# A graph network's relation weights: from one-hot counting to running sums along the sorted edges

## The edit

A new stage `weigh_relations` ahead of the alignment has the sorted edges in 128 runs of 1,662 columns. For each of the 8 relations it takes a mask of the edges of that relation, a running sum forward and one backward that start anew at each change of destination, and adds both: the count of an edge's (destination, relation), whose reciprocal is stored as an array over the edges. What a node has in the neighbouring partitions is carried in by two short scans across the partitions. The alignment gathers this array as a fifth one and turns it; the first convolution then runs the same `gather_pass` as the second. `count_relations` and `relation_pass` go away. The degree comes from a column of ones behind the 64 message columns, so the accumulator is 65 wide in the message pass.

```diff
+def weigh_relations(nc, mem, dram):
+    ctx = ExitStack()
+    W = EDGE_COLS
+    with ctx:
+        sb = lambda name, shape, dt=F32: ctx.enter_context(nc.sbuf_tensor(f"norm_{name}", shape, dt))
+        dst_i = sb("dst_i", [P, W], I32)
+        typ_i = sb("typ_i", [P, W], I32)
+        dst_f = sb("dst_f", [P, W])
+        typ_f = sb("typ_f", [P, W])
+        beside_i = sb("beside_i", [P, 4], I32)
+        beside = sb("beside", [P, 4])
+        same = sb("same", [P, W + 1])
+        in_end = sb("in_end", [P, 2, W])
+        mask = sb("mask", [P, W])
+        before, behind = in_end[:, 0, :], in_end[:, 1, :]
+        total = sb("total", [P, W])
+        ends = sb("ends", [P, 4, R])
+        whole = sb("whole", [P, 1])
+        across = sb("across", [R, 4 * P])
+        run = sb("run", [R, 2, P + 1])
+        carried = sb("carried", [P, 2 * R])
+        ends_ps = ctx.enter_context(nc.psum_tensor("norm_ends_ps", [R, 4 * P], F32))
+        carried_ps = ctx.enter_context(nc.psum_tensor("norm_carried_ps", [P, 512], F32))
+        sem = mem.sems
+        loaded, chain, counted, turned, stored = sem["load"], sem["dve_chain"], sem["dve_done"], sem["pe_done"], sem["store"]
+        cleared = sem["made"]
+        runs = lambda name: dram[name][0:EDGES_P].rearrange("(p c) -> p c", p=P)
+        block = ctx.enter_context(nc.Block())
+        @block.sync
+        def _(sp):
+            sp.dma_start(dst_i[:, :], runs("dst")).then_inc(loaded.sem, 16)
+            sp.dma_start(typ_i[:, :], runs("typ")).then_inc(loaded.sem, 16)
+            sp.wait_ge(cleared.sem, cleared.at(1))
+            sp.dma_start(beside_i[1:P, 0:2], runs("dst")[0:P - 1, W - 2:W]).then_inc(loaded.sem, 16)
+            sp.dma_start(beside_i[0:P - 1, 2:4], runs("dst")[1:P, 0:2]).then_inc(loaded.sem, 16)
+            sp.wait_ge(counted.sem, counted.at(3))
+            sp.dma_start(dram["norm"].rearrange("(p c) -> p c", p=P), total[:, :]).then_inc(stored.sem, 16)
+            sp.wait_ge(stored.sem, stored.at(16))
+        @block.tensor
+        def _(pe):
+            pe.wait_ge(counted.sem, counted.at(1))
+            for a in range(4):
+                ins = nc.tensor.transpose(ends_ps[:, a * P:(a + 1) * P], ends[:, a, :], mem.ident[:, :])
+            ins.then_inc(turned.sem, 1)
+            pe.wait_ge(counted.sem, counted.at(2))
+            nc.tensor.transpose(carried_ps[:, 0:R], run[:, 0, 0:P], mem.ident[0:R, 0:R])
+            nc.tensor.transpose(carried_ps[:, R:2 * R], run[:, 1, 1:P + 1], mem.ident[0:R, 0:R]).then_inc(turned.sem, 1)
+        @block.vector
+        def _(dve):
+            link = Links(chain)
+            nc.vector.memset(beside_i[:, :], -1).then_inc(cleared.sem, 1)
+            nc.vector.memset(run[:, :, :], 0.0).then_inc(*link.next())
+            dve.wait_ge(loaded.sem, loaded.at(64))
+            nc.vector.tensor_copy(dst_f[:, :], dst_i[:, :]).then_inc(*link.next())
+            nc.vector.tensor_copy(typ_f[:, :], typ_i[:, :]).then_inc(*link.next())
+            nc.vector.tensor_copy(beside[:, :], beside_i[:, :]).then_inc(*link.next())
+            dve.wait_ge(*link.done())
+            nc.vector.tensor_tensor(same[:, 1:W], dst_f[:, 1:W], dst_f[:, 0:W - 1], ALU.is_equal).then_inc(*link.next())
+            nc.vector.tensor_tensor(same[:, 0:1], dst_f[:, 0:1], beside[:, 1:2], ALU.is_equal).then_inc(*link.next())
+            nc.vector.tensor_tensor(same[:, W:W + 1], dst_f[:, W - 1:W], beside[:, 2:3], ALU.is_equal).then_inc(*link.next())
+            nc.vector.tensor_tensor(whole[:, :], dst_f[:, 0:1], dst_f[:, W - 1:W], ALU.is_equal).then_inc(*link.next())
+            nc.vector.tensor_scalar(mask[:, :], typ_f[:, :], 1.0, None, ALU.add).then_inc(*link.next())
+            dve.wait_ge(*link.done())
+            for side, edge in ((0, W - 1), (1, 0)):
+                nc.vector.scalar_tensor_tensor(in_end[:, side, :], dst_f[:, :], dst_f[:, edge:edge + 1], mask[:, :],
+                                               ALU.is_equal, ALU.mult).then_inc(*link.next())
+            nc.vector.tensor_tensor(ends[:, 2, :], bc(whole[:, 0], 1, R), bc(same[:, 0], 1, R), ALU.mult).then_inc(*link.next())
+            nc.vector.tensor_tensor(ends[:, 3, :], bc(whole[:, 0], 1, R), bc(same[:, W], 1, R), ALU.mult).then_inc(*link.next())
+            dve.wait_ge(*link.done())
+            for side in range(2):
+                for r in range(R):
+                    nc.vector.tensor_scalar(mask[:, :], in_end[:, side, :], float(r + 1), None, ALU.is_equal, ALU.add,
+                                            accum_out=ends[:, side, r:r + 1]).then_inc(*link.next())
+                    dve.wait_ge(*link.done())
+            dve.sem_inc(counted.sem, 1)
+            dve.wait_ge(turned.sem, turned.at(1))
+            nc.vector.tensor_copy(across[:, :], ends_ps[:, :]).then_inc(*link.next())
+            dve.wait_ge(*link.done())
+            nc.vector.tensor_tensor_scan(run[:, 0, 1:P + 1], across[:, 2 * P:3 * P], across[:, 0:P], 0.0, ALU.mult,
+                                         ALU.add).then_inc(*link.next())
+            nc.vector.tensor_tensor_scan(run[:, 1, P - 1::-1], across[:, 4 * P - 1:3 * P - 1:-1], across[:, 2 * P - 1:P - 1:-1], 0.0,
+                                         ALU.mult, ALU.add).then_inc(*link.next())
+            dve.wait_ge(*link.done())
+            dve.sem_inc(counted.sem, 1)
+            dve.wait_ge(turned.sem, turned.at(2))
+            nc.vector.tensor_copy(carried[:, :], carried_ps[:, 0:2 * R]).then_inc(*link.next())
+            nc.vector.memset(total[:, :], -1.0).then_inc(*link.next())
+            dve.wait_ge(*link.done())
+            for r in range(R):
+                nc.vector.tensor_scalar(mask[:, :], typ_f[:, :], float(r), None, ALU.is_equal).then_inc(*link.next())
+                dve.wait_ge(*link.done())
+                nc.vector.tensor_tensor_scan(before, same[:, 0:W], mask[:, :], carried[:, r:r + 1], ALU.mult,
+                                             ALU.add).then_inc(*link.next())
+                nc.vector.tensor_tensor_scan(in_end[:, 1, ::-1], same[:, W:0:-1], mask[:, ::-1], carried[:, R + r:R + r + 1], ALU.mult,
+                                             ALU.add).then_inc(*link.next())
+                dve.wait_ge(*link.done())
+                nc.vector.tensor_tensor(before, before, behind, ALU.add).then_inc(*link.next())
+                dve.wait_ge(*link.done())
+                nc.vector.tensor_tensor(before, before, mask[:, :], ALU.mult).then_inc(*link.next())
+                dve.wait_ge(*link.done())
+                nc.vector.tensor_tensor(total[:, :], total[:, :], before, ALU.add).then_inc(*link.next())
+                dve.wait_ge(*link.done())
+            nc.vector.reciprocal(total[:, :], total[:, :]).then_inc(*link.next())
+            dve.wait_ge(*link.done())
+            dve.sem_inc(counted.sem, 1)
+            link.close()
+    loaded.passed(64), cleared.passed(1), counted.passed(3), turned.passed(2), stored.passed(16)
...
@@ align_edges @@
-        raw_w = sb("align_raw_w", [P, 2, P])
+        raw_w = sb("align_raw_w", [P, 2, 2, P])
...
-                    for a, array in enumerate(arrays + [dram["ew"]]):
-                        out = raw_i[:, j, a, :] if a < 3 else raw_w[:, j, :]
+                    for a, array in enumerate(arrays + [dram["ew"], dram["norm"]]):
+                        out = raw_i[:, j, a, :] if a < 3 else raw_w[:, j, a - 3, :]
...
-                    nc.tensor.transpose(ps[j][:, 3 * P:4 * P], raw_w[:, j, :], mem.ident[:, :]).then_inc(turned.sem, 1)
+                    nc.tensor.transpose(ps[j][:, 3 * P:4 * P], raw_w[:, j, 0, :], mem.ident[:, :])
+                    nc.tensor.transpose(norm_ps[j][:, 0:P], raw_w[:, j, 1, :], mem.ident[:, :]).then_inc(turned.sem, 1)
...
+                    nc.vector.tensor_copy(mem.norm[:, cols], norm_ps[j][:, 0:P])
...
-def count_relations(nc, mem, dram):
...
-def relation_pass(nc, mem, dram, tag="rel", lag=4):
...
@@ add_and_build @@
-        columns = mem.acc[:, bass.ds(tiles[u] * C, C)]
-        nc.vector.tensor_tensor(columns, columns, ps[j % RING][:, u * C:(u + 1) * C], ALU.add).then_inc(added.sem, 1)
+        columns = mem.acc[:, bass.ds(tiles[u] * width, width)]
+        nc.vector.tensor_tensor(columns, columns, ps[j % RING][:, u * width:(u + 1) * width], ALU.add).then_inc(added.sem, 1)
...
@@ message_pass, W = C + 1 @@
-        messages = sb("messages", [P, 2, GROUP * C])
+        messages = sb("messages", [P, 2, GROUP, C + 1])
...
-                        ins = nc.tensor.matmul(ps[j % RING][:, u * C:(u + 1) * C], onehot[:, slot, :],
-                                               messages[:, j % 2, u * C:(u + 1) * C], start=True, stop=True)
+                        ins = nc.tensor.matmul(ps[j % RING][:, u * W:(u + 1) * W], onehot[:, slot, :],
+                                               messages[:, j % 2, u, :], start=True, stop=True)
...
+            nc.vector.memset(messages[:, :, :, C:W], 1.0).then_inc(ones_set.sem, 1)
...
```

(122 more changed lines are left out.)

6 lines of the change are left out of this document (3 added, 3 removed).

## What the kernel has to compute

```python
# block 1, twice (rgcn_conv): a mean for each (relation, destination)
seg = edge_type * N + dst
msg = x[src]
sums = segment_sum(msg, seg, num_segments=R * N)
cnt = segment_sum(ones, seg, num_segments=R * N)
mean = (sums / maximum(cnt, 1)[:, None]).reshape(R, N, C)
out = einsum('rnc,rcd->nd', mean, W) + x @ root + bias
...
# block 2: the sum of the messages over each destination, with a bias in every message
h = relu(concatenate([x[src], x[dst], edge_attr]) @ W1.T + b1)
agg = segment_sum(h @ W2.T + b2, dst)
```

## Baseline

| quantity | before |
|---|---|
| median time (3 runs) | 18542.12 us |
| the profiled execution: time / span | 18570.47 us / 18568.7 us |
| busy: PE / DVE / ACT / POOL | 11291.9 / 8341.6 / 3073.2 / 11997.4 us |
| share of the span | 61% / 45% / 17% / 65% |
| DVE's first wait, on the 3.4 MB of node features | lands at 19.76 us, issued at 1.35 us |
| granted TensorE clock, mean | 0.56 |

### One profiled run, no edit

The page is one execution under the profiler, slowest core; times in us unless marked ns, Lnnn a source line. Parts: engine busy times, 40 slices in busy tenths (PEclk is TensorE's granted clock), DMA queues, the critical chain, the costliest instruction groups (busy, mean ns, idle before and its releaser), DMA issues. The chain is left out here.

```text
span 18568.7 us, 261784 instructions
## 1 busy us (share of the span) xinstructions
PE 11291.9 (61%) x52269; PEld 10114.8 (54%) x52270; DVE 8341.6 (45%) x36943; ACT 3073.2 (17%) x8612; POOL 11997.4 (65%) x12452
## 2 busy tenths in 40 slices
PE   3688887333348888864444533334433337998996
PEld 2488885333337777744444433333333336888885
DVE  5544444333333333236666333332233334787787
ACT  0133332000001222220000100000000003555553
POOL 1177774777757777517777477775677772666664
PEclk9855556555557778755555555555555555555555
DMA  0111114111122222301111211112111121111114
GB/s 18 65 26 26 26 26 76 26 26 26 26 25 40 39 39 39 31 15 26 26 26 26 22 26 26 26 26 23 25 26 26 26 25 25 32 32 32 32 32 28
DMA packets 597663, 553.95 MB, mean 30 GB/s; under 512 B 310691, under 2 KB 371276, under 8 KB 597452
## 3 DMA queue, kind: packets, MB, share of 16 engines
q0 software_dynamic: 398224, 441.00, 16.1%
q1 hardware_dynamic: 199230, 111.12, 2.3%
HBM read 474.68 MB, written 76.52 MB: 30 GB/s over the span
## 5 line engine op out<-in xcount | busy, mean ns | idle before, releaser
L482 POOL DMA_INDIRECT gin_rows<-node_table,gin_index_now x5280 | 5026.4, 952 | 2473.3 <-issue 1601.2
L607 PE MATMUL gin_ps<-gin_rows,gin_onehot 128*128 128x64 f32 x10560 | 2599.5, 428 | 3978.0 <-DMA gin_rows<-node_table,gin_index_now 3978.0
L607 PEld LDWEIGHTS gin_ps<-gin_rows,gin_onehot 128*128 128x128 f32 x10560 | 2351.4, 328 | 4243.0 <-DMA gin_rows<-node_table,gin_index_now 4243.0
L482 POOL DMA_INDIRECT rel_rows<-relation_table,rel_index_now x3524 | 3339.9, 948 | 1919.2 <-issue 1039.1
L533 DVE TENSOR_TENSOR acc<-acc,gin_ps 128x64 f32 x5280 | 1131.1, 214 | 3856.0 <-PE gin_ps L607 3855.6
L1555 POOL DMA_INDIRECT sheaf_rows<-sheaf_table,sheaf_index_now x1792 | 1883.8, 1051 | 1199.8 <-ACT sheaf_index_now L1660 655.9
L482 POOL DMA_INDIRECT msgp_rows<-message_table,msgp_index_now x1764 | 1668.1, 946 | 709.1 <-issue 521.2
L533 DVE TENSOR_TENSOR acc<-acc,rel_ps 128x64 f32 x3520 | 768.8, 218 | 2559.2 <-PE rel_ps L607 1487.7
L544 DVE TENSOR_SCALAR gin_onehot<-iota,gin_drel_now,gin_weight_now 128x128 f32<-128x128 f32 x5280 | 1847.7, 359 | 0.0
L607 PE MATMUL rel_ps<-rel_rows,rel_onehot 128*128 128x64 f32 x3520 | 865.1, 427 | 1382.6 <-DMA rel_rows<-relation_table,rel_index_now 1382.6
L607 PEld LDWEIGHTS rel_ps<-rel_rows,rel_onehot 128*128 128x128 f32 x3520 | 784.0, 328 | 1463.9 <-DMA rel_rows<-relation_table,rel_index_now 1278.0
(11 more groups left out here) (328 smaller groups left out, 20084.5 us busy)
## 6 DMA issues: line engine op xcount, KB each, us to landing
gin_rows<-node_table,gin_index_now POOLq DMA_INDIRECT x5280
rel_rows<-relation_table,rel_index_now POOLq DMA_INDIRECT x3524
relation_table<-rel_table SPq DMA_DIRECT2D x52, 1024.0 KB
sheaf_rows<-sheaf_table,sheaf_index_now POOLq DMA_INDIRECT x1808
msgp_features<-in_features SPq DMA_DIRECT2D x1764, 16.0 KB
msgp_rows<-message_table,msgp_index_now POOLq DMA_INDIRECT x1764
node_table<-mlp_staged SPq DMA_DIRECT2D x52, 128.0 KB
sheaf_table<-shf_staged SPq DMA_DIRECT2D x26, 192.0 KB
```

The source lines that it names most:

```text
L482: nc.gpsimd.indirect_dma_start(out=rows[:, slot * width:(slot + 1) * width], out_offset=None, in_=table, in_offset=bass.IndirectOffsetOnAx ...
L607: ins = nc.tensor.matmul(ps[j % RING][:, u * C:(u + 1) * C], onehot[:, slot, :], rows[:, slot * C:(slot + 1) * C], start=True, stop=True)
```

## A guess before measuring

It took GpSimd's gathers to pace both convolutions and the counting stage to be exposed. Adding 195 us of new stage and 25 us of alignment and removing 515 us of counting gave -295 us: 18,247 us, range 18,190 to 18,315 us.

## Timing with the edit

New time over old: 0.9841, so faster.

The changed kernel takes 18,243.89 us (median of 4 runs, 18,239.04 to 18,245.96) against 18,542.47 us for the kernel before: a ratio of 0.9841, 95% interval 0.9827 to 0.9855, 299 us faster.

What follows compares the result with a forecast made beforehand.

Steps and rivals of the forecast that it cites:

- The first convolution's pass gives nothing in its plain form: First convolution: gathers go at GpSimd's pace, 1.25 us each, so removing turns, expansions, copies and scalings gains nothing.
- few us at its ends: First convolution's pass: the only gain allowed from its simpler form, a few us at its start and end.
- The counting stage is exposed, 515 us: Counting stage: nothing overlaps it, so removing it gains 503 us of matmuls plus about 12 us of other steps.
- The reading that VectorE's masks bound it: Counting stage: VectorE's 1,760 masks were taken as the bound of its 1,760 matmuls, 503 us.
- The new stage costs 195 us: Running sums ahead of the alignment: a serial VectorE stage over 1,662 columns, 195 us added with its exposed transfers.
- The compute terms: New stage on VectorE: full-width operations 83 us, 16 scans 58 us, masks and conversions 12 us, reciprocal 11 us.
- The transfers: New stage: loads of 1.7 MB and a store of 0.85 MB, exposed, 20 us; named among the weakest terms.
- The prices of the long operations: New stage on VectorE, 1,662 columns: some 1.94 us per full-width operation, 3.6 us per scan at 2.1 ns a column.
- The alignment costs 25 us: Alignment: 16 more gathers at 1.25 us each and their evacuations, 25 us added.
- The message pass keeps its pace with 65 columns: Message pass: the 65th column rides under GpSimd's pace and adds no time.
- The feared fall to 0.50: Message pass: TensorE's granted clock drops from 0.80, costing about 440 us, total 18,690 us; chance of slower 0.03.
- The sum took the rest of the program as unchanged: Whole kernel: only new stage, alignment and counting enter the net, 195 + 25 - 515 = -295 us.

## Afterwards

### Why the prediction was right, and where a step of it missed

The direction and the size held: 18,247 us was forecast and 18,243.89 us measured. The main cause of the measured outcome is that a serial counting stage of 517 us went away and a serial stage of 180 us and 23 us more of alignment took its place, net 314 us at the front. With the counting stage alone left out the kernel was 507 us faster. With the running sums alone left out of the changed kernel the weight load that follows came 180.3 us earlier. About 4 us more came from an earlier first gather, and 15 to 19 us were lost again in the sheaf stage, the program's last gathering block, which the change doesn't touch; 299 us remained. That the forecast came within 4 us is partly luck, as the last point below shows.

- **The first convolution's pass gives nothing in its plain form.** Held. GpSimd issued 401 gathers in 500 us with the lookups and 399 without, one each 1.25 us. With the pass alone replaced, its stage took 2,236.7 us, as before, and the whole kernel was 19 us slower rather than faster, which no trace explains. The "few us at its ends" were the 4 us by which the first gather comes sooner. In the trace a gather is 0.94 us on GpSimd with 0.30 us to the next one. The Trainium skill, in "Perfetto Trace Analysis", section "DMA Instruction — SWDGE (GPSIMD)", says that the end the profiler shows for such a DMA is when the last processor has finished generating descriptors, and not when the data have moved; by that reading these 0.94 us are GpSimd's own work, which agrees with a pace that did not change when the engines behind the gathers lost half their work.
- **The counting stage is exposed, 515 us.** Held: 516.8 us between its start and the next stage's first load. The reading that VectorE's masks bound it was not right. VectorE was busy for 71 of 100 us there, and of the 118.7 us that its masks waited 116.6 us were for TensorE; TensorE's matmuls in turn waited 81.1 us for the masks and 175.1 us for nothing that the profile shows:

```profile
L413 PE MATMUL count_table<-count_typ_hot,count_onehot 128*128 128x8 bf16 x1760 | 248.1, 186 | 256.2 <-issue 175.1 <-DVE count_onehot L438 81.1
```

  The price did not hang on that, since it came from the pace of 350 matmuls in 100 us.
- **The new stage costs 195 us.** Over-sized: 180 us. (The terms as they were put down sum to 194 us.) The compute terms were right: 43 full-width operations took 81 us (forecast 83), the 16 scans 58.6 us (58), the masks and conversions 13 us (12), the reciprocal 10.5 us (11). The transfers were the term that missed: 20 us were put down by the rate of the program's first load, 3.4 MB in about 18 us, but by that rate the 2.55 MB of loads and store are 14 us. VectorE waited 7.2 us for the loads and 4.3 us around the store, 11.5 us. The 7.2 us are no measure of the large loads: the wait ended with a load of 1 KB, the neighbouring partitions' values, which held the issuing queue for 4.57 us. The small steps took about 5 us instead of 10.
- **The prices of the long operations.** A full-width sum took 1.89 us for 1,662 columns. The Trainium skill, "Vector Engine (DVE) Microarchitecture Reference", section 5.2, gives 1.0417 ns a column and about 75 ns an instruction after queue overlap for one- and two-source operations, which as an estimate is 1.81 us. The trace agrees where the next instruction doesn't wait for the result: in the timeline (start, length, line, operation) the next one starts 1.81 us later, while the length of one, 1.89 us, is 5% above. Most of the new stage's instructions wait for the one before, and there the sums start 1.92 us apart.

```profile
60.17 1.89 DVE L372 TENSOR_TENSOR norm_same<-norm_dst_f 128x1661 f32<-128x1661 f32 x1
61.98 0.15 DVE L373 TENSOR_TENSOR norm_same<-norm_dst_f,norm_beside 128x1 f32<-128x1 f32 x1
...
111.47 1.89 DVE L414 TENSOR_TENSOR norm_in_end<-norm_in_end 128x1662 f32<-128x1662 f32 x1
113.39 1.89 DVE L416 TENSOR_TENSOR norm_in_end<-norm_in_end,norm_mask 128x1662 f32<-128x1662 f32 x1
```

  The scan took 3.67 us. The forecast took 0.15 us of a 98-column scan's 0.36 us as fixed and the rest as 2.1 ns a column, and then left the fixed part out of its 3.6 us; with it, 3.67 us is 2.1 ns a column again.
- **The alignment costs 25 us.** Held: 23.3 us, of which 21 us is VectorE's longer wait for the fifth gather (110.9 against 89.8 us).
- **The message pass keeps its pace with 65 columns.** Held: 400 gathers in 500 us at a granted clock of 0.79, between 1.2 and 2.4 GHz, as 401 at 0.80 before. The feared fall to 0.50 (1.2 GHz throughout) did not come. With 64 columns put back the whole kernel was 302 us faster than the kernel before instead of 299 us, and the pass took 2,226.9 us from first to last gather against 2,223.9 us with 65.
- **The sum took the rest of the program as unchanged.** This step failed. The front gained 314 us, not 295, and the sheaf stage gave 15 to 19 us back, so two errors of about the same size cancelled, by luck. The stage took 2,939.6 and 2,940.8 us in two executions of the kernel before and 2,958.7 and 2,955.3 us in two of the changed kernel; 2,955.7 us with only the relation pass replaced, 2,954.9 us with only the counting left out, 2,960.1 us with the accumulator back at 64 columns, and 2,916.4 us with the running sums alone left out of the changed kernel. So neither the wider accumulator nor the running sums is needed for it: two kernels with neither had it too. Its sign is the wait of TensorE at the matmuls that use the gathered rows: 285 and 286 us before, 307 and 304 us after, 302 to 306 us in the three edited kernels with the long stage, 278 us in the shortest. The stage isn't paced by its gathers alone: before the change its 1,808 gathers were about 1.6 us apart, not 1.25, and TensorE was busy for 2,539 of its 2,940 us. What sets this wait in a stage whose code is the same was not found and stays open.

### What to carry to other kernels

Ask of a stage what paces it before counting its work: 238 us of TensorE and 152 us of ScalarE in each 500 us went away here without a gain, since GpSimd issued a gather each 1.25 us in both forms, while the counting stage, which nothing overlaps, came out whole. Long VectorE operations on full rows could be priced within 5% here from single rows of the same width or from a slope, and 1,760 small one-hot builds were well replaced by some 70 long operations. A prediction finer than 0.1% of a long program needs an allowance for stages that the change doesn't touch; profile the kernel before twice, and some edited ones, to see which of them move. Lay two traces side by side only when their runs were made together: the same kernel took 18,535, 18,542 and 18,569 us at three times here, and traces of different times showed 17 us in passes that the change leaves alone.

### What the runs showed of the hardware

- The sheaf stage, in which several engines hand work around in small rings of buffers and TensorE is 86% busy at a mean granted clock of 0.51, took between 2,916 and 2,960 us depending on what was edited elsewhere in the program, and repeated within 4 us for each of the two programs that were profiled twice. The cause is open.
- The message pass has TensorE 84% busy at a mean granted clock of 0.80, while the relation pass of the kernel before had it 87% busy at 0.50; after the change the first stayed at 0.79 with a different pass ahead of it.
- The kernel before took 18,534.54 us in one group of runs and 18,568.83 us in another. Part of such a difference is in the passes that gather: the changed kernel's gin passes took 7,032.7 us in the first group, and 7,046.3 us in the second with only the message pass put back to 64 columns; the mean of their 5,280 gathers was 950 and 952 ns. What sets the level of a group is open.
- A full-width sum of 1,661 columns let the next instruction start 1.81 us after it where that one didn't wait for its result; sums of 1,662 columns that wait for each other started 1.92 us apart, though the length of each is 1.89 us in both cases.
